# A fused conv, attention and FFN kernel: new instruction orders at the image boundary and in the selection, and GpSimd's matrix builds without two waits

### Which function is being tuned?

```python
# layer 0: per-image kernels, depthwise 5x5 conv on 576 channels, squeeze and excite
out = silu(_bn(einsum('oc,bchw->bohw', exp_w, x)))          # expand
kern = einsum('be,eckl->bckl', rw, dw_w)                    # rw: softmax router on the image
out = silu(_bn(_dwconv_per_sample(out, kern)))              # the conv
x = x + _bn(einsum('boc,bchw->bohw', wpw, out * sc))        # project
# layer 1: group norm, similarities in a 7x7 window, top 8, softmax, weighted sum, layer norm, FFN
sims = einsum('bpc,bpwc->bpw', x_n, win_n); top_sim, top_idx = top_k(sims, 8)
# layer 2: FFT over the tokens, complex mix with relu, inverse FFT, projection; then an 8-bit FFN
xr = relu(X.real * rd - X.imag * idg + rb); xi = relu(X.imag * rd + X.real * idg + ib)
y = ifft(xr + 1j * xi).real
# layer 3: linear attention (no softmax), then a second 8-bit FFN (h = relu(q(x W1) + b1); y = q(h W2) + b2)
```

### What does the change do?

GpSimd loses the wait for `mixed` ahead of the next image's first 6 pairs, and the wait for `v_shift` ahead of pairs 8 to 15. The waits for the taps and for a free slot stay. TensorE and ScalarE get another order of the same work: fewer conv steps ahead of the group norm and the similarities, more in the selection (`conv(60)` ahead of `route(0)`, `conv(64)` instead of `conv(62)` between the first transposes); at the boundary `inverse(0)` is spread and `expand((8,))` goes between the last hidden product and the contraction. The second FFN's contraction waits for two of the three evictions instead of all.

```diff
                         def contract(l, p):
-                            pe.wait_ge(ready[f"ffn{l}_h16"], at[f"ffn{l}_h16"] + NQ)
+                            pe.wait_ge(ready[f"ffn{l}_h16"], at[f"ffn{l}_h16"] + NQ - l)
...
-                        conv(17)
+                        conv(16)
...
-                        conv(26)
+                        conv(24)
...
-                        conv(38)
+                        conv(35)
...
-                        conv(40)
+                        conv(37)
...
-                        conv(53)
+                        conv(50)
                         rest(4)
+                        conv(60)
                         route(0)
-                        conv(61)
...
                                 if t == 1:
-                                    conv(62)
+                                    conv(64)
...
-                        conv(86)
+                        conv(85)
...
                         expand((0, 1))
                         inverse(1, range(NFT))
+                        inverse(0, (0,))
                         expand((2, 3))
                         rest(15)
-                        expand((8,))
+                        inverse(0, (1, 2))
                         rest(16)
                         rest(17)
-                        inverse(0, (0, 1))
+                        inverse(0, (3,))
                         rest(18)
-                        inverse(0, (2, 3))
+                        expand((8,))
                         rest(19)
...
                                 if of_next:
                                     if p == 0:
                                         gp.wait_ge(ready["kerg"], at["kerg"] + 16 * RIN)
-                                        if b:
-                                            gp.wait_ge(ready["mixed"], at["mixed"] + 4)
...
-                        if a and b:
-                            gp.wait_ge(ready["v_shift"], at["v_shift"] + 1)
                         matrices(range(8, 16))
```

More of the change, by code:

```diff
@@ L644, in _ @@
                         conv(10)
+                        rest(0)
                         excite(0)
-                        rest(0)
                         expand((4,))
@@ L690, in _ @@
                                 if t == 2:
-                                    conv(42)
+                                    conv(39)
                                     rest(1)
@@ L700, in _ @@
                                 if t >= 2:
-                                    conv(42 + t)
+                                    conv(40 + t * 3 // 2 - 2)
                                 if t in (3, 5):
@@ L752, in _ @@
                                 product(p, cst["l1_w1"][:, n * C:(n + 1) * C], enh[:]).then_inc(ready["l1_h"], 1)
-                        conv(65)
+                        conv(67)
                         route(1)
@@ L760, in _ @@
                             m.then_inc(ready["l1_y"], 1)
-                        conv(70)
+                        conv(71)
                         if b:
@@ L766, in _ @@
                         rest(7)
-                        conv(72)
+                        conv(73)
                         rest(8)
@@ L1026, in _ @@
                         rest(2)
+                        rest(3)
                         keep("C", (4,))
-                        rest(3)
                         if b:
@@ L1032, in _ @@
                             A(e8[:], dif[:], ACT.Exp).then_inc(ready["top_exp"], 1)
+                        rest(4)
+                        if b:
                             act.wait_ge(ready["top_sum"], at["top_sum"] + 1)
                             A(l8[:], s8[:], ACT.Ln).then_inc(ready["top_log"], 1)
-                        rest(4)
-                        keep("C", (5,))
+                        if not b:
+                            keep("C", (5,))
                         if b:
@@ L1039, in _ @@
                             for t in range(NT):
+                                if t == 4:
+                                    keep("C", (5,))
                                 k0, kn = window(t)
@@ L1086, in _ @@
                                     A(s, s, ACT.Relu).then_inc(ready["rectified"], 1)
[L1087 to L1090, removed]
+                                    if part == 1:
+                                        if half_c == 0:
+                                            rest(12)
+                                        else:
+                                            keep("C", (8,))
                         else:
@@ L1105, in _ @@
                         rest(15)
-                        keep("E", (8,))
                         rest(16)
                         rest(17)
-                        rest(18)
                         if b:
@@ L1112, in _ @@
                             A(odd_k[0], PB[0:C, 0, NEV:2 * NEV], ACT.Identity, scale=bnf[:, 0, 0:1]).then_inc(ready["odd_k"], 1)
+                        rest(18)
+                        keep("E", (8,))
                         silu_conv(range(NB - 1))
```

### Where does the old version spend its time?

One profiled execution on the slowest core, in us unless ns is written; L12 is line 12 of the kernel. 1 busy time (PEld: TensorE's weight loads), 2 busy tenths in 40 slices (PEclk: granted clock), 3 DMA queues, 4 the chain that ended last, 5 costly groups with the idle time before them and its releaser, 6 DMA issues. The chain is left out here.

```text
span 7024.4 us, 130226 instructions
## 1 busy us (share of the span) xinstructions
PE 6429.9 (92%) x47744; PEld 4431.2 (63%) x47744; DVE 4558.7 (65%) x14119; ACT 3638.2 (52%) x8525; POOL 2395.5 (34%) x2576
## 2 busy tenths in 40 slices
PE   5899999998999999899999989999999899999986
PEld 3666666666666666666666666666666666666664
DVE  1566666666666666576666666666666666676664
ACT  2455555555555555455555555555555555555553
POOL 3333333333333333333333333333333333333320
PEclk9999999999999999999999999999999999999996
DMA  4233233232332232332332323323323323323320
GB/s 95 53 65 69 54 72 69 55 72 56 65 74 56 64 75 57 63 74 52 69 71 53 71 58 64 74 56 65 73 56 65 74 58 63 74 58 63 73 45 6
DMA packets 775623, 443.87 MB, mean 63 GB/s; under 512 B 383985, under 2 KB 762115, under 8 KB 774946
## 3 DMA queue, kind: packets, MB, share of 16 engines
q1 hardware_dynamic: 774946, 435.15, 29.4%
HBM read 23.76 MB, written 19.27 MB: 6 GB/s over the span
## 5 line engine op out<-in xcount | busy, mean ns | idle before, releaser
L1477 POOL TENSOR_TENSOR wmat<-c_diag,kerg 128x320 f32<-128x320 f32 x2304 | 2045.9, 930 | 2422.2 <-issue 1260.8
L491 PE MATMUL PA<-hR,wmat 128*64 128x196 f32 x23040 | 2303.4, 345 | 128.2 <-PEq L1506 45.6
L491 PEld LDWEIGHTS PA<-hR,wmat 128*64 128x64 f32 x23040 | 1588.3, 141 | 805.5 <-issue 526.8
L869 ACT ACTIVATE accR<-PA 128x392 f32<-128x392 f32 x576 | 285.7, 496 | 764.9 <-PE PA L491 754.4
L553 PE MATMUL PB<-accC,wps 128*96 128x448 f32 (+3 forms) x1280 | 485.0, 521 | 1.2 <-DVE wps L1156 1.2
L1494 POOL TENSOR_TENSOR v<-enh,x 96x784 f32<-96x784 f32 x64 | 120.2, 1879 | 979.0 <-DVE enh L1373 979.0
L520 PE MATMUL PA<-xcur,c_exp_w 96*128 96x392 f32 x1024 | 420.2, 523 | 27.7 <-ACT h1p L879 20.6
L879 ACT ACTIVATE h1p<-PA,bn 128x392 f32<-128x392 f32 x512 | 338.5, 677 | 202.3 <-PE PA L520 192.6
L1205 DVE BATCH_NORM_STATS2 st<-PD 98x6 f32<-98x96 f32 x1536 | 271.2, 248 | 234.2 <-PE PD L560 234.2
L735 PE MATMUL PB<-big,vT 112*96 112x112 f32 (+1 forms) x2432 | 351.4, 287 | 68.1 <-ACT big L1051 68.1
L1335 DVE TENSOR_TENSOR big<-PC,c_mask 112x308 f32<-112x308 f32 (+2 forms) x448 | 200.5, 448 | 276.0 <-PE PC L698 268.6
(11 more groups left out here) (229 smaller groups left out, 11533.8 us busy)
## 6 DMA issues: line engine op xcount, KB each, us to landing
hR<-h1p SPq DMA_DIRECT2D x1024, 106.0 KB, 2.3
hR<-h1p SPq DMA_DIRECT2D x512, 212.0 KB, 4.9
accC<-accR SPq DMA_DIRECT2D x512, 196.0 KB, 3.5
hR<-h1x SPq DMA_DIRECT2D x512, 53.0 KB, 4.6
kerg<-kernp SPq DMA_DIRECT2D x512, 50.0 KB, 2.4
xcur<-in_x SPq DMA_DIRECT2D x64, 294.0 KB, 4.9
out_dram<-xw SPq DMA_DIRECT2D x64, 294.0 KB, 6.2
accC<-accR SPq DMA_DIRECT2D x128, 98.0 KB, 2.7
```

The lines of the kernel that those rows point to most:

```text
L491: ins = pe.matmul(PA[64 * t:64 * t + 64, bank("C", q), p % 2 * CW:(p % 2 + 1) * CW], wmat[:, p % WSLOTS, t, dx].rearrange("p c r -> p (c r ...
L869: A(accR[:, n % ASLOTS, :], src, ACT.Identity).then_inc(ready["kept"], 1)
L1477: m = gp.tensor_tensor(wmat[:, p % WSLOTS, t], cst["diag"][:].unsqueeze(1).unsqueeze(3).to_broadcast([128, K5, GC, ROUT]), taps.unsqueeze( ...
```

### How fast was the old version?

| | us |
|---|---|
| median of 3 runs | 7031.85 (7021.62 to 7032.22) |
| profiled execution, its own time | 7026.16 |
| its span | 7024.4 |
| TensorE matmul busy | 6429.9 (92%) |
| VectorE busy | 4558.7 (65%) |
| ScalarE busy | 3638.2 (52%) |
| GpSimd busy | 2395.5 (34%) |

### What was predicted before the run?

TensorE, 92% busy, was taken to bound the kernel. Per image +6.2 +1.6 -2.5 -0.5 = +4.8 us, over 62 full images +298 us, gave 7330 us, slower, range 7040 to 7520 us.

### What happened to the run time?

The edit saved 1.1% of the run time.

| | before | after |
|---|---|---|
| median, us | 7026.74 | 6949.51 |
| range, us | 7020.46 to 7032.22 | 6943.53 to 6965.8 |
| ratio to before | | 0.9894, 95% interval 0.9873 to 0.9915 |
| span of the profiled execution, us | 7024.4 | 6942.3 |
| TensorE busy in it, us | 6429.9 | 6432.3 |

A forecast was written before the change was run, and what follows sets the result against it.

The forecast's parts named there:

- The step that failed: Mix of layer 2: first two-input VectorE step held to the end of GpSimd's burst, TensorE losing 6.2 us per image.
- The rival: Mix: VectorE slips between GpSimd products, normalisation loses nothing; -1.7 us per image, about 6925 us; chance of faster 0.14.
- The return at the boundary: Contraction: GpSimd's burst ends before VectorE's L1442, so TensorE's wait there goes, winning 2.5 us per image.
- The normalisation's loss: Layer 1 normalisation: earlier builds meet its small two-input steps under fewer conv steps, costing 1.6 us per image.
- The orders' gain: Selection: its new order wins 0.5 of the 1.1 us per image that TensorE waits there.

### Why was the prediction wrong?

It forecast 7330 us, slower, and the kernel took 6949.5 us, faster. The change takes out two waits of GpSimd, one for the mix of layer 2 (`mixed`) and one for the normalisation of layer 1 (`v_shift`), and gives TensorE and ScalarE new orders.

**The step that failed: a two-input step of VectorE inside GpSimd's builds is held to the end of the builds.** The prediction read this from one step at the boundary, which was held for about 4 us, and put 6.2 us per image on the mix of layer 2, more than its whole sum. In the changed kernel the mix steps get in between two products: 0.87 to 1.05 us instead of 0.56. TensorE's wait for them is 29 us over the whole run, some 0.5 us per image, and about 0.3 more (20.5 us) for the FFN's input, whose VectorE step queues behind them. The first mix step even escaped, since the builds began 8.0 us after the first tap transfer was issued and not 5.9. The trace of the kernel before had shown a step that got in already, a few us behind the one that was held (start us, us, engine, line, operation):

```profile
3449.95 2.93 DVE L1140 SCALAR_TENSOR_TENSOR wpw<-c_pw,rw,wpw 128x480 f32<-128x480 f32 x3
...
3451.45 3.96 POOL L1477 TENSOR_TENSOR wmat<-c_diag,kerg 128x320 f32<-128x320 f32 x4 [7.35 <-PE PA L491]
```

These three steps, with both tensors in SBUF, take 2.23 us in most images. Here the third meets four products and ends 0.7 us later, not at the end of the four; in about a third of the images they take 2.8 to 3.3 us.

**The rival, at 6925 us, came near the measured time by luck.** It had the mix right, that VectorE slips in between two products, but it put nothing on the normalisation, which cost 3.8 us per image, a gain of 0.5 on the new orders, which brought 2.4, and a gain of 1.2 on the boundary and the mix together, which brought 2.5. These errors nearly cancel.

**The return at the boundary, forecast 2.5 us per image, met its size by luck.** The wait at the contraction fell from 159.1 to 40.8 us, as the prediction had it. With the new orders, taking out the wait for the mix (with the normalisation's wait kept) brought 158 us, 2.5 us per image net of the mix's own loss. But only 47 us of the span's 160 are idle time, and 112 are TensorE busy time, 6433.4 to 6321.0 us, a term that the prediction lacked: the pause at the contraction had been followed by a fall of the granted clock to 1.2 GHz. Without the pause it stayed at 2.4 in the image looked at, and over the run the time at the lower clock fell from 657 to 346 us.

**The normalisation's loss, forecast 1.6 us per image, was mis-sized.** With GpSimd's wait for the normalisation put back, the changed kernel took 6712.0 us, 4.4% less than before: the removal of that wait costs 233 us, 3.8 per image. Of the span's 234 us, 123 are idle time, mostly TensorE waiting for the normalised rows (3.5 to 85.8 us) and for the eviction that queues behind (0.6 to 49.5 us), and 111 are busy time; with the 112 won at the boundary this leaves TensorE's busy time where it was, 6429.9 us before and 6432.3 after. Behind these pauses the clock fell to 1.2 GHz in 32 of the 64 images, 175 us in all, against the last image alone, 8 us, with the wait put back.

**The orders' gain, forecast 0.5 us per image, was far too small.** With both GpSimd waits kept the new orders alone took 6870.2 us, some 150 us or 2.4 per image less than before. TensorE's wait in the selection fell from 68.1 to 1.0 us as a whole, and with it waits that the prediction had not looked at: for the conv's evictions (43.7 to 0.5), for the linear attention's matrix (22.8 to 0.3) and for the expand's evictions (20.6 to 1.3). Which of the many edits of the orders brings which of these is not shown.

**The main cause of the measured outcome** is the new orders, which alone bring some 150 us, and of which the two removed waits take back half: 6870.2 us with the orders alone, 6949.5 with the waits gone as well. Step by step: orders about -150 us, wait for the mix taken out -158, wait for the normalisation taken out +233, together about -77, as measured. The steps add up because each starts from the one before; in another order they come out otherwise. Under the old orders the same removal of both waits gained 48 us (7018.3 to 6970.6), and the new orders on top of that brought only 21 (6970.6 to 6949.5). No run took out the wait for the normalisation under the new orders with the wait for the mix kept. The new orders put fewer conv steps ahead of the normalisation's transposes; with the old orders its lateness cost TensorE 72.0 us of waiting and no wait for the eviction of note (0.6 us), and the clock fell behind it in the last image alone. That the smaller cover makes the difference is argued from these rows; no run changed the cover alone.

### What carries over to other kernels?

A wait that keeps one engine out of another's stage is to be judged stage by stage: of the two that were removed together, under the new orders one was worth 158 us and the other cost 233. What a removal is worth also hangs on the rest of the change: the same two removals gained 48 us under the old orders and cost 79 under the new. A single held instruction is no price for a contention; ask how often the other engine got in elsewhere in the same trace. And count a pause of TensorE with what follows it: in the normalisation 123 us were lost as idle time and 111 as longer busy time, with the lower clock behind the pauses.

### What did the runs show of the hardware?

Two-input steps of VectorE and GpSimd's builds slow each other by turns: 12 products of the next image took 10.50 us in the kernel before, with the mix kept out, and 11.87 us in the changed kernel, where four products behind or around the mix steps took some 1.2 us instead of 0.9, and the three mix steps among them lost 0.31, 0.49 and 0.31 us. The Trainium skill says in "SBUF — State Buffer", section "Who interferes with whom", that a VectorE instruction with two SBUF inputs contends with a GpSimd instruction that reads SBUF. The Trainium skill says in "SBUF — State Buffer", section "SBUF: two separate sides", that whichever of the two starts first gets the shared port pair for the whole instruction. The trace agrees for the mix, where a step lost less than one product's 0.9 us. It does not agree for the step at the boundary, which asked during one product and was held through the next four as well. The longest took 4.66 us, 4.67 written as the other kind of instruction, and 5.07 on one run of columns in place of two rows; why it was not let in is open.

TensorE's clock fell to 0.50 of full speed not only behind the one pause of 2.0 us at the contraction, but also behind three of 0.5 to 0.8 us within 4 us. It did so in some images and not in others: the same three pauses, 210 us later, left the clock at 1.00.
